# Decoder layer on one core: the order of the first loads, the zero fill, a PSUM bank, the plan of the expert tiles, and where the output bias of the cross attention is added

**Trace summary.** The page is one execution under the profiler, slowest core; times in us unless marked ns, Lnnn a source line. Parts: engine busy times, 40 slices in busy tenths (PEclk is TensorE's granted clock), DMA queues, the critical chain, the costliest instruction groups (busy, mean ns, idle before and its releaser), DMA issues.

```text
span 1089.0 us, 38750 instructions
## 1 busy us (share of the span) xinstructions
PE 897.6 (82%) x14299; PEld 732.2 (67%) x14299; DVE 680.9 (63%) x2070; ACT 503.2 (46%) x1798; POOL 440.6 (40%) x485
## 2 busy tenths in 40 slices
PE   2656999899998999999999997638999999999100
PEld 2544678688787877878787875426888888888100
DVE  1124578778787887888888887623444444444598
ACT  1333446556465565656565552204555555555100
POOL 4000034435354353535444444542555555555200
PEclk9768899999999999999999998658999999999655
DMA  6999034451111111111111122313545454444697
GB/s 213 420 428 401 13 96 132 113 178 46 32 46 30 34 42 32 47 32 46 32 46 32 42 71 80 110 32 112 160 157 160 157 160 157 159 158 151 220 316 265
DMA packets 82675, 140.48 MB, mean 129 GB/s; under 512 B 14144, under 2 KB 67008, under 8 KB 80448
## 3 DMA queue, kind: packets, MB, share of 16 engines
q1 hardware_dynamic: 62272, 66.64, 20.6%
q0 software_dynamic: 17920, 37.84, 10.1%
q10 hardware_dynamic: 2304, 33.56, 7.3%
HBM read 62.29 MB, written 75.69 MB: 127 GB/s over the span
## 4 chain that ended last, share of the span: by engine, by line
PE 75%; DMA 9%; DVE 7%; POOL 3%; issue 3%; ACT 2%; another core or an unknown queue 1%; DVEq 0%; SPq 0%; POOLq 0%; ACTq 0%
PE TA L522 8%; PE S L522 8%; PE S L731 7%; PE QQ L716 6%; PE KK L716 6%; PE KK L551 5%; PE QQ L551 5%; PE QQ L542 4%; PE KK L531 4%; DMA c_t<-in_ctxT 4%; DMA resid<-in_x 4%; DVE w L1208 3%; PE S L604 3%; PE TB L586 3%; PE TB L517 2%
## 5 line engine op out<-in xcount | busy, mean ns | idle before, releaser
L1264 POOL DMA_INDIRECT expert_rows<-hrow,slot x128 | 124.1, 969 | 288.5 <-DVE slot L1104 239.5
L1307 POOL DMA_INDIRECT results<-v_s,dcol x160 | 153.6, 960 | 134.7 <-issue 84.3
L1271 POOL DMA_INDIRECT token_lists<-tid,slot x128 | 126.0, 984 | 39.0 <-issue 39.0
L731 PE MATMUL S<-w,v_t 128*128 x320 | 102.1, 401 | 0.1
L716 PE MATMUL QQ<-w,kblk 128*128 x320 | 83.3, 383 | 0.0
L716 PE MATMUL KK<-w,kblk 128*128 x320 | 82.8, 382 | 0.0
L1170 DVE COPY v_s<-S 128x256 f32<-128x256 f32 x160 | 68.0, 425 | 23.2 <-PE S L731 8.7
L522 PE MATMUL TA<-w,c_t 128*128 128x512 f32 x128 | 68.6, 661 | 10.5 <-DMA c_t<-in_ctxT 10.5
L531 PEld LDWEIGHTS KK<-w 32*32 32x32 f32 x4096 | 43.6, 110 | 37.7 <-issue 37.5
L1279 POOL TENSOR_TENSOR resid<-resid,y 128x256 f32<-128x256 f32 x32 | 23.9, 746 | 111.0 <-DVE y L962 110.3
L1163 DVE TENSOR_TENSOR ao<-QQ,ao 128x128 f32<-128x128 f32 x80 | 23.3, 292 | 70.3 <-ACT ao L871 69.4
(11 more groups left out here) (224 smaller groups left out, 2141.7 us busy)
## 6 DMA issues: line engine op xcount, KB each, us to landing
expert_rows<-resid ACTq DMA_DIRECT2D x16, 2048.0 KB, 29.6
soft<-expert_rows SPq DMA_DIRECT2D x160, 128.0 KB, 2.1
w<-results SPq DMA_DIRECT2D x32, 512.0 KB, 4.7
w<-in_w SPq DMA_DIRECT2D x5, 2048.0 KB, 11.4
c_t<-in_ctxT SPq DMA_DIRECT2D x32, 128.0 KB
out<-soft SPq DMA_DIRECT2D x32, 128.0 KB, 3.5
resid<-in_x SPq DMA_DIRECT2D x3, 1024.0 KB, 15.4
results<-v_s,dcol POOLq DMA_INDIRECT x160
```

The costliest lines, as they stand in the source:

```text
L731: mm(S[:, 2 + st.par(3), 0:D], agT[:, st.par(3), :], w2[:, bass.ds(e, 1), :].rearrange("p o d -> p (o d)"), start=True, stop=True).then_in ...
L1264: gp.indirect_dma_start(out=expert_rows_d, out_offset=bass.IndirectOffsetOnAxis(ap=slot[:, st.par(C), k:k + 1], axis=0), in_=hrow[:, st.pa ...
L1271: gp.indirect_dma_start(out=list_d, out_offset=bass.IndirectOffsetOnAxis(ap=slot[:, st.par(C), k:k + 1], axis=0), in_=tid[:, st.par(C), k: ...
L1307: gp.indirect_dma_start(out=results_d, out_offset=bass.IndirectOffsetOnAxis(ap=dcol[:, st.par(SCATTER, 8):st.par(SCATTER, 8) + 1], axis=0) ...
```

**Timings so far.**

- median of 3 runs: 1089.56 us (1086.81 to 1094.1)
- profiled execution: 1090.67 us, span 1089.0 us
- mean granted clock of TensorE: 0.906
- busy: TensorE, VectorE, ScalarE, GpSimd: 897.6, 680.9, 503.2, 440.6 us
- chain that ended last: PE 75%, DMA 9%, DVE 7%, POOL 3%, issue 3%

**Computes.**

```python
# x, ctx: 4096 tokens x 256; 16 heads of 16; 32 experts, 4 chosen per token
x = x + linear_attn(layernorm(x))           # chunks of 64, causal, q and k each a product of two features
n = layernorm(x)
Q, K, V = n @ Wq.T + bq, ctx @ Wk.T + bk, ctx @ Wv.T + bv
w = softmax(einsum('bshd,bsgd->bshg', Q, K))    # across the heads of one token
x = x + einsum('bshg,bsgd->bshd', w, V) @ Wo.T + bo
n = layernorm(x)
h = rmsnorm(n) * norm_w
ids, p = top_k(softmax(h @ gate.T), 4); p = p / p.sum()
routed = sum over k of p[k] * expert[ids[k]](h)  # silu(h @ w1) * (h @ w3) @ w2, capacity 1024 rows
x = x + n + routed + shared_expert(h)
```

**Modification.**

- Head: part of the constants get a semaphore of their own (c_head), and the zeros of the lent region are written by VectorE; twelve of the first loads are issued by ScalarE; tokens come in parts of 1, 1, 14 and 16 tiles.
- Fill: four context buffers in place of two, the first four loaded, with the 14 token tiles, before the fill is issued. The list buffers then lie in the third and fourth.
- Bank: the transposed cross attention goes to bank 3 of S in place of bank 1, so the Q projection no longer waits for attT.
- Plan: the block numbers (eid) are worked out ahead of the list load; the list sums are made inside the expert pipeline, ahead of its third step.
- Bias: bo is added to the residual row by GpSimd in stage A2, behind the normalisation that reads it; the matmul of the identity with the bias is gone.

```diff
-        c_t = sb("c_t", [P, 2, KC, P])
+        c_t = sb("c_t", [P, 4, KC, P])
...
-        list_f = lists[:, 1, :].rearrange("p (c l) -> p c l", c=EC)
-        list_i = lists[:, 0, :].rearrange("p (c l) -> p c l", c=EC).bitcast(I32)
+        list_f = c_t[:, 3].rearrange("p k t -> p (k t)").rearrange("p (c l) -> p c l", c=EC)
+        list_i = c_t[:, 2].rearrange("p k t -> p (k t)").rearrange("p (c l) -> p c l", c=EC).bitcast(I32)
...
-        X_PARTS = [(0, 1), (1, 2), (2, 8), (8, 16), (16, 24), (24, 32)]
+        X_PARTS = [(0, 1), (1, 2), (2, 16), (16, 32)]
-        c_in = [sem("c_in0"), sem("c_in1")]
+        c_in = [sem(f"c_in{n}") for n in range(4)]
...
-            for n, name in enumerate(("fq1", "fq2", "fk1", "fk2")):
-                sp.dma_start(f_t[:, n, :], a[name]).then_inc(s["fold_in"], 16)
-            sp.dma_start(f_b[:], a["fb"]).then_inc(s["fold_in"], 16)
-            sp.dma_start(hn_w[:], a["hn_w"]).then_inc(s["fold_in"], 16)
-            sp.dma_start(w_o_raw[:], a["woT"].rearrange("(k p) d -> p k d", p=P)).then_inc(s["fold_in"], 16)
 
             def load_x(part):
                 a_, b_ = X_PARTS[part]
                 sp.dma_start(resid[:, a_:b_, :], x_d[a_ * P:b_ * P, :].rearrange("(t p) d -> p t d", p=P)).then_inc(x_in[part], 16)
 
-            for t in range(2):
-                load_x(t)
-                sp.dma_start(c_t[:, t, :, :], ctxT_d[:, :, bass.ds(t * P, P)]).then_inc(c_in[t], 16)
+            def load_c(t):
+                sp.dma_start(c_t[:, t % 4, :, :], ctxT_d[:, :, t * P:(t + 1) * P]).then_inc(c_in[t % 4], 16)
+
+            load_x(0)
+            load_x(1)
             sp.dma_start(w_v[:], a["wvT"].rearrange("(k p) d -> p k d", p=P)).then_inc(s["w_in"], 16)
             sp.dma_start(W_q[:], a["WqT"].rearrange("(k p) d -> p k d", p=P)).then_inc(s["w_in"], 16)
             sp.dma_start(W_kv[:, :, 0, :], a["WkT"].rearrange("(k p) d -> p k d", p=P)).then_inc(s["w_in"], 16)
             sp.dma_start(W_kv[:, :, 1, :], a["WvT"].rearrange("(k p) d -> p k d", p=P)).then_inc(s["w_in"], 16)
             sp.dma_start(W_o[:], a["WoT"].rearrange("(k p) d -> p k d", p=P)).then_inc(s["w_in"], 16)
             sp.dma_start(b_x[:], a["xb"].rearrange("(o n) d -> o n d", o=1).to_broadcast([P, 4, D])).then_inc(s["w_in"], 16)
-            sp.dma_start(nw[:], a["nw"].to_broadcast([P, D])).then_inc(s["w_in"], 16)
-            sp.dma_start(w_gate[:], a["gateT"].rearrange("(k p) e -> p k e", p=P)).then_inc(s["w_in"], 16)
-            sp.dma_start(w_sgu[:, :, 0, :], a["sg"].rearrange("(k p) f -> p k f", p=P)).then_inc(s["w_in"], 16)
-            sp.dma_start(w_sgu[:, :, 1, :], a["su"].rearrange("(k p) f -> p k f", p=P)).then_inc(s["w_in"], 16)
-            sp.dma_start(w_sd[:], a["sd"]).then_inc(s["w_in"], 16)
-
-
-
-            sp.wait_ge(s["setup_done"], 1)
+            load_x(2)
+            for t in range(4):
+                load_c(t)
+
+
+
+            sp.wait_ge(s["c_setup"], 1)
...
-                if st.n < 2:
-                    load_x(2 + st.n)
                 if st.n == HEAD:
                     sp.wait_ge(z_in, 16 * FILLS)
-                    load_x(4)
-                    load_x(5)
-
-                if not st.fixed or 2 <= st.n < NT:
-                    st.wait("kv_ps", A2)
-                    gate(sp, s["tick"])
-                    sp.dma_start(c_t[:, st.q, :, :], ctxT_d[:, :, bass.ds(st.n * P, P)]).then_inc(c_in[st.q], 16)
+                    load_x(3)
+
+                if 4 <= st.n < NT:
+                    sp.wait_ge(s["kv_ps"], st.n - 3)
+                    load_c(st.n)
...
-            sp.wait_ge(sent[0], 16 * TOPK * (NT // 2))
-            sp.wait_ge(sent[1], 16 * TOPK * (NT // 2))
-            sp.dma_start(list_i[0:ER, :, :], list_d[0:E * CAP, :].rearrange("(c r p) o -> r c (p o)", c=EC, p=P)
-                         ).then_inc(s["lists_in"], 16)
...
+            for par in range(2):
+                sp.wait_ge(sent[par], 16 * TOPK * (NT // 2))
+            sp.dma_start(list_i[0:ER, :, :], list_d[0:E * CAP, :].rearrange("(c r p) o -> r c (p o)", c=EC, p=P)
+                         ).then_inc(s["pad_in"], 16)
...
+                    st.wait("attT_ok", T2 + 1)
                     project(S[:, 3, 0:D], oT, w_o, "wo_ps")
...
-                    pe.wait_ge(c_in[st.par(A2)], st.dma(A2))
-                    project(TA[:], c_t[:, st.par(A2)], W_kv.rearrange("p k n d -> p k (n d)"), "kv_ps")
+                    pe.wait_ge(c_in[st.tile(A2) % 4], 16 * (st.tile(A2) // 4 + 1))
+                    project(TA[:], c_t[:, st.tile(A2) % 4], W_kv.rearrange("p k n d -> p k (n d)"), "kv_ps")
...
-                    st.wait("attT_ok", T2 + 1)
+                    st.wait("x1_ok", A2)
                     st.wait("s_ok", A1)
-                    flip(S[:, 1, D:2 * D], att, "attT_ps")
+                    flip(S[:, 3, D:2 * D], att, "attT_ps")
...
-                    st.wait("attT_ok", T2)
                     st.wait("x1T_ok", A2)
                     project(S[:, 1, 0:D], x1T, W_q, "Q_ps")
...
-                    mm(S[:, 2, 0:D], ident[:], b_x[:, 3, :], start=True, stop=False)
                     st.wait("attT_ok", T2)
-                    project(S[:, 2, 0:D], attT, W_o, "Wo_ps", biased=True)
+                    project(S[:, 2, 0:D], attT, W_o, "Wo_ps")
...
             pe.wait_ge(s["table_ok"], 2)
-            pe.wait_ge(s["table_ok"], 3)
-            for c in range(EC):
-                mm(S[:, 0, 0:MT], list_f[0:ER, c, :], hot[0:ER, c, :], start=(c == 0), stop=(c == EC - 1))
             for c in range(EC):
                 mm(S[0:2, 1, 0:MT], ecol[0:ER, c, :], hot[0:ER, c, :], start=(c == 0), stop=(c == EC - 1))
             for c in range(EC):
-                mm(S[:, 3, 0:E], ones[0:ER, :], past[0:ER, c, :], start=(c == 0), stop=(c == EC - 1))
-
-            for c in range(EC):
                 last = mm(S[:, 2, 0:MT], ones[0:ER, :], hot[0:ER, c, :], start=(c == 0), stop=(c == EC - 1))
             last.then_inc(s["table_ps"], 1)
-            pe.wait_ge(s["plan_ok"], 1)
+
+            def list_sums():
+                pe.wait_ge(s["table_ok"], 3)
+                for c in range(EC):
+                    mm(S[:, 0, 0:MT], list_f[0:ER, c, :], hot[0:ER, c, :], start=(c == 0), stop=(c == EC - 1))
+                for c in range(EC):
+                    last = mm(S[:, 3, 0:E], ones[0:ER, :], past[0:ER, c, :], start=(c == 0), stop=(c == EC - 1))
+                last.then_inc(s["table_ps"], 1)
+
+            pe.wait_ge(s["eid_ok"], 1)
...
+                if st.n == 2:
+                    list_sums()
+                    pe.wait_ge(s["plan_ok"], 1)
...
             act.preload_act_table_set("natural_log_exp_and_others")
+            for n, name in enumerate(("fq1", "fq2", "fk1", "fk2")):
+                act.dma_start(f_t[:, n, :], a[name]).then_inc(s["fold_in"], 16)
+            act.dma_start(f_b[:], a["fb"]).then_inc(s["fold_in"], 16)
+            act.dma_start(hn_w[:], a["hn_w"]).then_inc(s["fold_in"], 16)
+            act.dma_start(w_o_raw[:], a["woT"].rearrange("(k p) d -> p k d", p=P)).then_inc(s["fold_in"], 16)
+            act.dma_start(w_sgu[:, :, 0, :], a["sg"].rearrange("(k p) f -> p k f", p=P)).then_inc(s["w_in"], 16)
+            act.dma_start(w_sgu[:, :, 1, :], a["su"].rearrange("(k p) f -> p k f", p=P)).then_inc(s["w_in"], 16)
+            act.dma_start(w_sd[:], a["sd"]).then_inc(s["w_in"], 16)
+            act.dma_start(w_gate[:], a["gateT"].rearrange("(k p) e -> p k e", p=P)).then_inc(s["w_in"], 16)
+            act.dma_start(nw[:], a["nw"].to_broadcast([P, D])).then_inc(s["w_in"], 16)
             for n in range(4):
                 act.wait_ge(s["fold_ps"], n + 1)
                 nc.scalar.copy(w_f[:, n, :, :], S[:, n % 2, :].rearrange("p (k d) -> p k d", k=KC)
                                ).then_inc(s["fold_done"], 1)
             act.wait_ge(s["setup_done"], 1)
+            act.wait_ge(s["c_setup"], 1)
...
-                    copy(attT[:], tiles(S[:, 1, D:2 * D]), "attT_ok")
+                    copy(attT[:], tiles(S[:, 3, D:2 * D]), "attT_ok")
...
-            act.wait_ge(s["plan_ok"], 1)
-                    if st.on(8):
-                        act.wait_ge(eo_out[st.par(8, 4)], st.dma(8, 4))
-                        gate(act, s["tick"])
-                    nc.scalar.copy(dcol[:, st.par(0, 8):st.par(0, 8) + 1], rows_u[:, bass.ds(st.n, 1)])
+                    if st.n == 2:
+                        act.wait_ge(s["plan_ok"], 1)
+                    if st.on(10):
+                        act.wait_ge(eo_out[st.par(10, 4)], st.dma(10, 4))
+                    nc.scalar.copy(dcol[:, st.par(2, 8):st.par(2, 8) + 1], rows_u[:, bass.ds(st.n - 2, 1)])
...
-            v.wait_ge(s["c_setup"], 1)
+            nc.vector.memset(lent[:, 4096:7168], 0.0).then_inc(s["linked"], 1)
+            link()
+            v.wait_ge(s["c_head"], 1)
...
                     st.wait("Wo_ps", C)
+                    st.wait("bo_ok", C)
```

(76 more changed lines are left out.)

**Effect.** Faster: a run takes 4.8% less time than it did.

The kernel after takes 1040.18 us (median of 4 runs, 1036.15 to 1041.11), against 1091.83 us for the kernel before in the same comparison: a ratio of 0.952, 95% interval 0.947 to 0.957. The profiled execution took 1041.11 us, with a span of 1039.4 us and a mean granted clock of 0.921. The time lies inside the predicted range, near its slow end; the point was 20 us too low.

What follows compares the result with a forecast made beforehand. TensorE, busy 143.1 of 150 us, was taken to set the 32 steady steps, with transfers holding it up ahead and a serial plan behind. 1089.6 - 36 (head) - 24 (steps) - 9 (plan) = about 1020 us, range 1003 to 1042.

Steps and rivals of the forecast that it cites:

- The head's term: Start of the kernel: TensorE's idle time regained through earlier token and context loads and earlier folds, 36 us.
- The prediction's slow case: Head and steps: unfinished token load holds the second step until the fill's end, GpSimd's sum delays scatters and VectorE; 1101 us.
- The bank's term: 32 steps: the other bank removes TensorE's waits for attT, up to 20 us, counted as 10.
- The bias term: 32 steps: removing the bias matmuls from TensorE saves 0.43 us in each, 14 us.
- hidden, as predicted: Steps: GpSimd, 46% busy, should hide the added bias sum.
- The plan's term: Between steps and experts: expert tiles start earlier; the third still waits for list load and sums, gaining about 9 us.
- a loss of 20 us: Head: a mild form of the late token load loses 20 us of the gain, setting the range's upper end, 1042 us.
- The slower case of 1101 us: Strongest way to end slower: late token load shares engines with the fill, GpSimd's sum delays scatters and VectorE; slower 0.01.

**Why the prediction was right, and which of its terms were off.**

**What made the kernel faster.** The order of the first transfers, more than anything else. Before, 14 token tiles were queued together with the zero fill: 768 KB of them took 39.7 us to land, and the third tile waited; a context tile then queued behind another 1 MB of tokens, and held TensorE for 10.5 us more. After, 1792 KB of tokens go ahead of the fill and land in 15.1 us, and GpSimd's first residual sum comes at 93.7 us in place of 124.6, which is 30.9 of the 49.6 us between the two profiled executions. With the tokens alone put back behind the fill that sum came at 111.8 us, and the kernel took 1052.8 us in place of 1040.2: 12.6 us, the largest share that was tested alone. Next comes the bank, 9 to 12 us. The plan's share and the rest of the head's are read from the traces and weren't tested alone.

The Trainium skill, "Trainium Kernel Development and Optimization", section "Key Constraints", says that transfers issued from SyncE, ScalarE and GpSimd all run on the same 16 DMA engines and interleave. By that, another queue is no way around the fill; this case's traces agree: the tokens were on SyncE's queue and the fill on ScalarE's, and it took an earlier place to get them out of the way.

**The head's term, 36 us: right in its mechanism, 5 us too large.** The prediction took TensorE's idle time for what could be regained, about 5 us of it from an earlier start of the folds, and said that the fill by then costs little. The folds start only 2.8 us earlier (12.56 us in place of 15.38), as they now wait for their loads. And the fill still costs. ScalarE spends 6.0 us on issuing four of its transfers in the fourth step, and TensorE stops for 3.04 and 1.51 us on nothing the profile shows while the DMA engines are full. With half the fill the kernel took 1026.2 us, 13 to 14 us less, and about half of that came ahead of the first residual sum (87.0 us in place of 93.7). What the issuing and the pauses are worth alone wasn't measured. The prediction's slow case did begin to come true: the large token load, asked for at 6.2 us, landed 15.1 us later, when the first transfers of the fill had been issued (from 18.15 us on). It held nothing, as the third tile was wanted only near 45 us.

**The context buffers** were counted as part of the head. With two loaded ahead in place of four the kernel took 1038.5 us, the same: the wait for the third context tile had come from the tokens ahead of it in the queue, and went with them. (TensorE wanted that tile near 100 us before, 10.5 us ahead of its landing at 110.7; what it reached near 66 us was the first.) With the tokens back behind the fill and four buffers loaded ahead, TensorE didn't wait for a context tile either. So each of the two changes removes that wait without the other.

**The bank's term, 10 us: right in size.** With the transposed attention back in its old bank, and TensorE waiting for its copy again, the kernel took 1049.6 us, against 1040.2 us for the kernel after, and 1037.8 and 1038.5 us for the bias back on TensorE and for two context buffers, both on the same chip and with the new bank. The prediction had read 10.5 us of such waits in 300 us, up to 20 us in all, and halved it because another wait might take their place. No other did; with the old bank put back the waits themselves were fewer (6.8 us in the same 300 us).

**The bias term, 14 us: wrong. Beside the new bank it was worth nothing that can be measured.** This is the step that failed: 0.43 us of matmuls in each of 32 steps was taken for time, as TensorE was busy 95% of the time (143.1 of 150 us). With the bias back on TensorE the kernel took 1037.8 us (ratio to before 0.954, interval 0.951 to 0.958), and without any bias, on either engine, 1039.4 us (0.954, 0.950 to 0.958); with the bias on GpSimd it is 1040.2 us (0.952, 0.947 to 0.957). TensorE gives the 0.43 us back in the same step: two groups of 64 small matmuls of the weighted values take 0.97 to 0.99 us where they took 0.82 to 0.84, and the first begins 0.11 us later, 0.39 us together. In all seven kernels without the bias matmuls the median group takes 0.97 to 0.98 us, in the two with them 0.83 and 0.84 us. GpSimd's sum is not the cause, as the groups are slow without it. A pause of TensorE ahead of the Q projection doesn't cure it, as they are slow with the old bank's waits. Nor does the number of instructions alone set the step: with the context's projection halved, at the same number, the quiet step went from 17.9 to 17.5 us. Why the small matmuls take longer without the bias matmuls stays open.

One thing no run separates. From the tenth to the last tile of the linear attention the mean step was 18.9 us before, 18.5 us with the old bank and the bias on GpSimd, and 18.2 us with the new bank, whether the bias was on GpSimd or on TensorE. So the bias matmuls may have cost something beside the old bank (18.9 against 18.5, one profile each); beside the new one they didn't. The two terms can't be taken as a plain sum.

**GpSimd's added sum is hidden, as predicted, but not free.** GpSimd was 46% busy, and the sum fitted in, yet a VectorE instruction beside it, the 128 x 4 subtraction dl, took 0.79 us in place of 0.21 us in the median step. Without the sum it took 0.21 us again, and the kernel's time didn't change, so VectorE had the slack as well. The Trainium skill, "Perfetto Trace Analysis", section "Optimizing Scalar/DVE Operations", says that GpSimd and VectorE share an SBUF read port, so that moving work between them might not help. The trace agrees with the sharing, by the 0.58 us. When the context's projection was halved, TensorE waited for VectorE's mask of the chosen experts for 0.38 us a step; that VectorE's 0.58 us is part of that wait is argued only.

**The plan's term, 9 us: right, 7.6 us measured.** From the last residual sum to the third expert tile it took 22.8 us in place of 30.3. The third tile is held as forecast, by the list load (2.42 us) and the sums behind it: from the start of the list load it took 6.2 us in place of 15.3, the predicted 9. But the last scatter of the token numbers, ahead of that load, took 4.27 us to land in place of 2.73 us (3.7 to 4.3 us in all eight kernels with the new plan), and that is the missing part. The loads of the first four row blocks now run beside it; whether they slow it wasn't tried.

**The sum.** 30.9 + 11.8 + 7.6 - 0.7 = 49.6 us, where 69 were predicted. In the steps 12 us are missing, in the head 5, in the plan 1.4, and the end lost 0.7. The 12 us fit a bias term of nothing and a bank term of about its size, but the 11.8 us of the steps is one profile against another and can't prove the split. Of the head's 5 us, 2 are the folds; the rest fits what the fill still costs, which no run took apart. That the range held is in part luck: its slow end had room for a loss of 20 us, given for a token load that would come late, and it was mostly the bias that used it up. The slower case of 1101 us stands in the prediction without a sum, and nothing like it came.

**What to carry to other kernels.**

A transfer that the first stages need goes ahead of any bulk transfer, whatever queue either is on; when a second stall stands behind the first in the chain, ask whether it queued behind the same transfer before buying buffers for it. On an engine that is 95% busy a removed instruction is not yet removed time: put it back alone, or leave it out altogether, and time that, before its row is counted at full length. And when a bulk transfer has left the chain of waits, halve it once: here no wait for the fill or for a tile behind it was left in the chain, and half the fill was still worth 13 us.

**What the runs showed of the hardware.**

- While the 33.5 MB fill ran and the DMA engines moved 420 to 430 GB/s in all, 768 KB of tokens on the other queue took 39.7 us to land, about 20 GB/s, and 39.8 us again in the kernel with the tokens put back. The fill's rows are 16 KB long per partition, the tokens' 1 KB; whether that sets the shares wasn't tried.
- A group of 64 matmuls of 32 x 32 for the weighted values takes 0.83 to 0.84 us (median) in kernels with two bias matmuls in TensorE's stream and 0.97 to 0.98 us in those without, at a granted clock of 1.00 from 460 to 580 us. The scores, groups of the same shape, have a median of 0.75 us in every kernel.
- GpSimd's 0.73 us tensor_tensor in SBUF stretches a VectorE instruction of 0.21 us to 0.79 us.
- TensorE pauses that end on nothing in the profile: between 20 and 110 us the longest was 1.4 us before and 1.5 to 3.6 us in the seven other kernels with the whole fill; with half the fill there was none. Between 110 and 200 us every kernel had some, of up to 0.9 to 2.6 us, the one with half the fill too, so the fill is not their only cause.
